# One conv-and-scan kernel on one Trainium2 core: the convolution along W from F(2,3) to F(4,3), worked in units of two slabs

## Chip, cores and metric

The kernel runs on one core of a Trainium2 chip. The time is the device time of one execution in microseconds (us), the median of several executions. The engines are TensorE (PE; its weight loads are PEld), VectorE (DVE), ScalarE (ACT), GpSimd (POOL) and SyncE (SP), which here only issues DMAs. Each runs its own list of instructions in order, and semaphores join them.

## What is computed

The input is `x` of 16 images, 128 channels, 64 by 64. The reference, cut to what matters:

```python
v  = round(clip(layernorm_c(x) * input_factor, -1, 1) * 127) / 127 * 0.6
fv = v + 0.1 * v**3                                   # zero-padded 3x3 patches of it
for i in range(3): outs[i] = conv3x3(fv, g_pos[i] - g_neg[i])
adc  = lambda y: clip(round(y * 0.01 * 256) / 256, -16, 16)
mem  = adc(outs[2]) + 4*adc(outs[0]) + 2*adc(outs[1]) + 1*adc(outs[2])
t    = x + mem * output_factor + bias
wx   = batchnorm(layernorm_t(t) @ W.T)                # over all tokens
y_n  = sigmoid(wx_n + y_(n-1) @ V.T)                  # a scan over 4096 positions
out  = t + y
```

## The kernel before

`phase1` makes `t` and `wx` for 64 slabs, four to an image; a slab is 128 channels by 1024 positions (32 rows of W by 32 columns). `phase2` does the batch norm and the scan in windows streamed from DRAM. The change is in `phase1`, and in one prefetched window less for `phase2`.

The three weight sets are convolved along W by the Winograd form F(2,3): two outputs from four transformed inputs ("components", `COMPS = 4`), with the three taps of the other direction summed in the accumulators. Inputs and weights are split into a high and a low float16 part, so a component of a slab is 9 matmuls of 128x512 (3 taps by high*high, low*high, high*low; `conv`, L898 to L918). A slab is 3 x 4 x 9 = 108 matmuls.

The engines run a software pipeline in steps, one slab a step (`Step`, `run`; steps 2 to 57 in a loop of eight). In step g:

- DVE and ACT prepare slab g+5: statistics (`stats_x`, `means_x`, `reciprocal_x`), `normalise` on ACT, three quantising operations on DVE (`clip_low`, `clip_high`, `dac_round`), transposes on PE (`transpose_q`, L853), `square` on ACT, `cubic` on DVE (L722).
- POOL forms the four input components of slab g+4 (`diff`, L380), ACT their high parts (`high_parts`, L478), POOL their low parts (L388).
- PE convolves slab g in twelve components (`conv`); ACT copies the first out of PSUM (`copy_m1`), DVE makes the two outputs (`m2_sums`, `even_w`, `odd_w`), ACT rounds (`adc_round`, L438), DVE clips and sums (`adc_clip` L675, `adc_sum` L681).
- The tail of slab g-1: `scale_out` on ACT, `residual` on DVE, then on PE the transposes of `t` (`transpose_t`), the product with W (`times_w`) and its transpose (`transpose_w`), with statistics on DVE (`stats_t`, `means_t`, `reciprocal_t`, `bn_tile`) and scaling and copies on ACT (`std_t`, `w_normalise`, `copy_wx`).

The order is written out by hand for each engine: `step` of DVE (L769), of ACT (L508), and `BETWEEN` on PE (L922), which puts the tail's PE work between components. `transpose_q` and `transpose_t` share one PSUM bank (`ln_bank`), so `transpose_q` waits until the DVE has read both halves of the transposed `t` (`t_stats`, L856).

## Time and profile before

| | us |
|---|---|
| median of 3 runs (2200.43 to 2203.35) | 2202.15 |
| the profiled execution | 2202.05 |
| its span, first to last instruction | 2200.2 |
| PE busy in the span | 2032.9 |
| DVE busy | 1714.2 |
| ACT busy | 1276.6 |
| POOL busy | 826.6 |

A busy PE is not one at its peak, because matmuls overlap: their pace is read from the distance between starts. Times of other engines are durations; two that follow each other on one engine overlap by some 0.1 us. "idle before, releaser" is how long an engine stood and what ended it.

### The profile page before, as it was taken

The page shows a single profiled execution, that of the slowest core. Times are in us where ns is not written, and L with a number is a line of the kernel's source. Part 1 is how long each engine was busy: PE and PEld are TensorE (multiplying, and loading weights), DVE is VectorE, ACT ScalarE, POOL GpSimd, SP SyncE. Part 2 cuts the span into 40 slices and gives each one's busy share as a digit, 9 for nine tenths or more (in the row PEclk, how much of TensorE's full clock was granted, in tenths as well). Part 3 has the DMA queues.
Part 4 walks back from the last instruction along what each step waited for, and adds up shares of the span by engine and source line. Part 5 has one row for each costly group of instructions (what it writes and reads, how often), then busy time and mean ns, then how long its engine had stood idle before and what let it go on. Part 6 is the DMA issues. An engine that isn't in the chain of part 4 may idle for free. (4 is left out here: it accounts for less than half of the span.)

```text
span 2200.2 us, 35430 instructions
## 1 busy us (share of the span) xinstructions
PE 2032.9 (92%) x10626; PEld 1122.9 (51%) x10626; DVE 1714.2 (78%) x4458; ACT 1276.6 (58%) x2699; POOL 826.6 (38%) x555
## 2 busy tenths in 40 slices
PE   0399999999999999999999999999999999968895
PEld 0145555455545554555455545555455555557784
DVE  7678887888878887888788878887888876667785
ACT  3556655555555665555555556655555553368895
POOL 5633333333333333333233333333333330006666
PEclk9999999999999999999999999999999999989997
DMA  4022222222222221222222222222222213367998
GB/s 171 10 65 62 70 66 78 77 77 78 78 78 78 77 62 56 77 78 77 79 77 77 77 76 63 66 67 78 77 77 77 68 58 120 111 269 312 409 385 347
DMA packets 95168, 241.20 MB, mean 110 GB/s; under 512 B 5728, under 2 KB 72160, under 8 KB 88544
## 3 DMA queue, kind: packets, MB, share of 16 engines
q1 hardware_dynamic: 94944, 238.57, 30.7%
q8 instruction: 96, 1.57, 0.3%
q14 instruction: 128, 1.05, 0.2%
HBM read 137.89 MB, written 100.66 MB: 108 GB/s over the span
## 5 line engine op out<-in xcount | busy, mean ns | idle before, releaser
L915 PE MATMUL bank<-arena,Uh 128*128 128x512 f16 x3456 | 1185.2, 388 | 6.6 <-POOL arena L388 4.8
L380 POOL TENSOR_TENSOR arena<-arena 128x510 f32<-128x510 f32 (+1 forms) x256 | 319.8, 1280 | 702.9 <-DVE arena L729 695.7
L915 PEld LDWEIGHTS bank<-arena,Uh 128*128 128x128 f16 x3456 | 338.5, 98 | 425.1 <-issue 11.3
L442 ACT ACTIVATE Y<-Y,round_col,cs_col 128x1024 f32<-128x1024 f32 x192 | 237.4, 1237 | 524.7 <-DVE Y L669 524.7
L915 PE MATMUL bank<-arena,Ul 128*128 128x512 f16 x1152 | 447.4, 388 | 0.0
L915 PE MATMUL bank<-H,Ul 128*128 128x512 f16 x1152 | 446.9, 388 | 0.0
L915 PE MATMUL bank<-H,Uh 128*128 128x512 f16 x1152 | 446.9, 388 | 0.0
L678 DVE TENSOR_SCALAR Y<-Y 128x1024 f32<-128x1024 f32 x192 | 168.2, 876 | 145.5 <-ACT Y L442 142.7
L388 POOL TENSOR_TENSOR arena<-arena,H 128x510 f16<-128x510 f32 (+1 forms) x128 | 174.4, 1384 | 219.4 <-ACT H L487 219.3
L388 POOL TENSOR_TENSOR arena<-arena 128x510 f16<-128x510 f32 (+1 forms) x128 | 181.9, 1442 | 181.6 <-ACT arena L487 181.6
L1130 POOL TENSOR_TENSOR arena<-arena,y_w 128x2048 f32<-128x2048 f32 x32 | 145.1, 4546 | 243.5 <-ACT y_w L1151 233.9
L1260 PE MATMUL zp<-y_w,vt 128*128 128x128 f32 x1152 | 203.3, 327 | 33.3 <-ACT y_w L1151 25.1
L669 DVE TENSOR_TENSOR Y<-arena,bank 128x512 f32<-128x512 f32 x192 | 130.9, 682 | 126.7 <-PE bank L915 126.7
L429 ACT ACTIVATE arena<-arena,nm_x,rs_x 128x128 f32<-128x128 f32 x512 | 203.9, 480 | 38.8 <-DVE nm_x L639 38.8
L1151 ACT ACTIVATE y_w<-z,shift 128x128 f32<-128x128 f32 x576 | 193.2, 395 | 34.3 <-DVE z L1188 21.0
L1260 PEld LDWEIGHTS zp<-y_w,vt 128*128 128x128 f32 x1152 | 177.0, 201 | 59.7 <-ACT y_w L1151 32.2
L451 ACT ACTIVATE wn<-bank,rs_t 128x128 f32<-128x128 f32 x512 | 145.9, 368 | 82.5 <-DVE rs_t L644 82.5
L915 PEld LDWEIGHTS bank<-arena,Ul 128*128 128x128 f16 x1152 | 112.8, 98 | 124.5 <-issue 0.6
L915 PEld LDWEIGHTS bank<-H,Ul 128*128 128x128 f16 x1152 | 112.7, 98 | 124.4
L915 PEld LDWEIGHTS bank<-H,Uh 128*128 128x128 f16 x1152 | 112.9, 98 | 122.2
L664 DVE TENSOR_TENSOR Y<-arena,bank 128x512 f32<-128x512 f32 x192 | 129.7, 676 | 34.7 <-PE bank L915 34.1
L458 ACT ACTIVATE arena<-arena,bias_col,so_col 128x1024 f32<-128x1024 f32 x64 | 79.4, 1241 | 127.4 <-DVE arena L688 127.4
(88 smaller groups left out, 2528.2 us busy)
## 6 DMA issues: line engine op xcount, KB each, us to landing
arena<-in_x_tok SPq DMA_DIRECT2D x64, 512.0 KB, 6.2
arena<-in_x SPq DMA_DIRECT2D x64, 512.0 KB, 5.1
t_scratch<-t_buf SPq DMA_DIRECT2D x64, 512.0 KB, 3.3
wx_scratch<-wx_buf SPq DMA_DIRECT2D x64, 512.0 KB, 5.9
out<-arena SPq DMA_DIRECT2D x16, 2048.0 KB, 19.5
arena<-t_scratch SPq DMA_DIRECT2D x15, 2048.0 KB, 15.4
wx_w<-wx_scratch SPq DMA_DIRECT2D x6, 2048.0 KB, 21.0
arena<-wx_scratch SPq DMA_DIRECT2D x6, 2048.0 KB, 15.2
```

The costliest lines, as they stand in the source:

```text
L380: nc.gpsimd.tensor_tensor(diff[:, c, 0:n, :], a, b, op).then_inc(s["diff_ready"], 1)
L388: nc.gpsimd.tensor_tensor(L[img][place], diff[:, c, 0:n, :], H[img][place], ALU.subtract)\
L429: last = nc.scalar.activation(q[:, tile_cols(k)], x_tok_cols(st, k), ACT.Identity, bias=nm_x[:, k:k + 1], scale=rs_x[:, k:k + 1])
L442: nc.scalar.activation(yi, yi, ACT.Identity, bias=round_col[:, i:i + 1], scale=cs_col[:, i:i + 1]).then_inc(s["adc_rounded"], 1)
L451: last = nc.scalar.activation(wn[:, t, k, :], wt_bank[t][:, tile_cols(k)], ACT.Copy, scale=rs_t[:, t, k:k + 1])
L664: nc.vector.tensor_tensor(Y[:, i, :, 0, :], half(s_sum), half(conv_bank[2]), ALU.add)\
L669: nc.vector.tensor_tensor(Y[:, i, :, 1, :], half(s_dif), half(conv_bank[3]), ALU.subtract)\
L678: nc.vector.tensor_scalar(flat(i), flat(i), (ROUND - QCLIP) * w, (ROUND + QCLIP) * w, ALU.max, ALU.min)\
L915: last = nc.tensor.matmul(out_, weights[:, c, g, tap, :], moving[place], start=(n == 0), stop=(n == 3 * TAPS - 1))
L1130: last = nc.gpsimd.tensor_tensor(tt, tt, yy, ALU.add)
L1151: nc.scalar.activation(y_w[:, slot, g * GI:(g + 1) * GI, jj, :], z[:, g, jj % 2, :, :], ACT.Sigmoid, bias=shift[:, 0:1]).then_inc(y_ready[ ...
L1260: nc.tensor.matmul(cols(zp[g][jj % 2]), vt[:, :], prev_y(slot, jj, g), start=True, stop=True)\
```

## The change

Along W the form is now F(4,3): four outputs from six components, on 16 quads of rows. Two slabs that share the same columns are one unit, so a component of a set is 9 matmuls of 128x512 for two slabs: 162 matmuls a unit where 216 stood. Of the output transform, the sum of components 1 and 2, the sum of 3 and 4, and the adding of components 0 and 5 are done by accumulating in PSUM; for the last two, DVE first writes its part of the output into the bank (`w0`, `w3` in `outputs`), and the matmuls add to it. A set has two banks, `bank_a` and `bank_b`, of which there are two pairs; `bank_c` holds one difference. `wt_bank` is one bank instead of two.

A step is still a slab, and two steps are a unit: half 0 (even g) and half 1 (odd g), each with an order of its own on every engine. Each half has nine components. The clip of the ADC and the residual go from DVE to POOL; DVE's three quantising operations become two; the scale of input and the additions for F(4,3) spread over DVE (`inner_parts`), POOL (`differences`, `products`) and ACT (`scaled_differences`). ACT rounds components 0 and 5 straight from PSUM. The tail comes two steps later (slab g-3). `x_buf` and `x_tok_buf` have two places instead of four, and the window `t` 0 is no longer loaded ahead of `phase2`.

The core of the diff; what it names besides is `dac_low` and `dac_high` (one DVE operation each), `difference_12`, `sum_1` (2048 elements a partition) and `sum_2` (1024, twice).

```diff
-COMPS = 4
+COMPS = 6
...
+            def differences(st):
+                q0, q1 = quads(st)
+                n = (q1 - q0) * 4 * K
+                st.slabs(pool, "wide_ready", 5)
+                st.slabs(pool, "m34_ready", 4)
+                st.slabs(pool, "m05_ready", 4)
+                first = q0 * 4 * K
+                nc.gpsimd.tensor_tensor(D[:, 0:n], wide[:, first + 2 * K:first + 2 * K + n], wide[:, first:first + n],
+                                        ALU.subtract).then_inc(s["diff_ready"], 1)
...
+                st.slabs(pool, "lo_ready", 4, 3)
+                nc.gpsimd.tensor_tensor(F[:, 1, 0:n], pq[:, :, 1], pq[:, :, 0], ALU.add)
+                nc.gpsimd.tensor_tensor(F[:, 2, 0:n], pq[:, :, 1], pq[:, :, 0], ALU.subtract).then_inc(s["m12_ready"], 1)
+                st.slabs(pool, "diff_ready", 5)
+                st.slabs(pool, "o2_ready", 5)
+                nc.gpsimd.tensor_tensor(F[:, 3, 0:n], dd[:, :, 2], oo, ALU.add)
+                nc.gpsimd.tensor_tensor(F[:, 4, 0:n], dd[:, :, 2], oo, ALU.subtract).then_inc(s["m34_ready"], 1)
+                st.slabs(pool, "d4_ready", 5)
+                nc.gpsimd.tensor_tensor(F[:, 0:6:5, 0:n].rearrange("c m q k -> c q m k"), dd[:, :, 2:4], dd4, ALU.subtract)\
+                    .then_inc(s["m05_ready"], 1)
+
+            def low_parts(st, n):
+                img, p, cols, comps, (q0, q1) = place_of(st, n)
...
+            def adc_clip(st, k):
+                i = k % SETS
+                w = SET_ORDER[i][1]
+                nc.gpsimd.tensor_scalar(y_set(i), y_set(i), (ROUND + QCLIP) * w, (ROUND - QCLIP) * w, ALU.min, ALU.max)\
+                    .then_inc(s["clipped"], 1)
...
+                if st.half == 0:
+                    if st.transform:
+                        scaled_differences(st)
+                    if st.conv:
+                        copy_m1(st, 0)
+                    if st.transform:
+                        high_parts(st, 0)
+                    if last.tail:
+                        copy_wx(last, 1)
+                    if st.conv:
+                        copy_m3(st, 0)
+                    if st.transform:
+                        high_parts(st, 1)
+                    if st.prep:
+                        std_x(st)
+                        normalise(st)
+                    if st.conv:
+                        copy_sum(st, 0)
+                    if st.finish:
+                        round_inner(st, -1)
+                        round_outer(st, -1, 0)
+                        round_outer(st, -1, 3)
+                    if st.transform:
+                        high_parts(st, 2)
+                    if st.tail:
+                        std_t(st, 0)
+                        w_normalise(st, 0)
+                    if st.conv:
+                        copy_m1(st, 1)
+                    if st.tail:
+                        std_t(st, 1)
+                    if st.finish:
+                        scale_out(st, 0)
+                    if st.conv:
+                        copy_m3(st, 1)
+                    if st.tail:
+                        w_normalise(st, 1)
+                        copy_wx(st, 0)
+                    if st.prep:
+                        square(st)
+                    if st.finish:
+                        scale_out(st, 1)
...
+                else:
+                    if st.conv:
+                        copy_sum(st, 1)
+                    if st.transform:
+                        scaled_differences(st)
+                    if st.conv:
+                        round_inner(st, 0)
+                        round_outer(st, 0, 0)
+                    if st.transform:
+                        high_parts(st, 0)
+                    if last.tail:
+                        copy_wx(last, 1)
+                    if st.prep:
+                        std_x(st)
+                    if st.conv:
+                        round_outer(st, 0, 3)
+                    if st.transform:
+                        high_parts(st, 1)
+                    if st.prep:
+                        normalise(st)
+                    if st.transform:
+                        high_parts(st, 2)
+                    if st.conv:
+                        copy_m1(st, 2)
+                    if st.tail:
+                        std_t(st, 0)
+                    if st.conv:
+                        copy_m3(st, 2)
+                    if st.tail:
+                        w_normalise(st, 0)
+                    if st.conv:
+                        round_inner(st, 1)
+                        copy_sum(st, 2)
+                        round_outer(st, 1, 0)
+                    if st.tail:
+                        std_t(st, 1)
+                        w_normalise(st, 1)
+                    if st.conv:
+                        round_outer(st, 1, 3)
+                    if st.tail:
+                        copy_wx(st, 0)
+                    if st.prep:
+                        square(st)
...
+            def outputs(st, k):
+                i = k % SETS
+                a, b = bank_a[pair_of(st, k)][:, :], bank_b[pair_of(st, k)][:, :]
+                st.sets(dve, "M4_done", k + 1)
+                st.sets(dve, "D_done", k + 1)
+                nc.vector.tensor_tensor(a, S_s, b, ALU.add).then_inc(s["w0_done"], 1)
+                st.sets(dve, "m3_copied", k + 1)
...
+                nc.vector.scalar_tensor_tensor(out=Y[:, i, :, 2, :], in0=by_k(b), scalar=4.0, in1=by_k(S_s),
+                                               op0=ALU.mult, op1=ALU.add).then_inc(s["y2_done"], 1)
+                st.sets(dve, "d_done", k + 1)
+                nc.vector.scalar_tensor_tensor(out=Y[:, i, :, 1, :], in0=by_k(d), scalar=2.0, in1=by_k(bank_c[:, :]),
+                                               op0=ALU.mult, op1=ALU.add).then_inc(s["y1_done"], 1)
+                st.sets(dve, "y2_done", k + 1)
+                nc.vector.scalar_tensor_tensor(out=b, in0=d, scalar=8.0, in1=bank_c[:, :], op0=ALU.mult, op1=ALU.add)\
+                    .then_inc(s["w3_done"], 1)
...
+                    if st.finish:
+                        outputs(st, -1)
+                    if st.prep:
+                        stats_x(st)
+                        await_stats_x(st)
+                    if last.tail:
+                        bn_tile(last, 0)
+                    if st.prep:
+                        means_x()
+                    if st.finish:
+                        sum_1(st)
+                    if st.prep:
+                        reciprocal_x(st)
+                    if st.conv:
+                        difference_12(st, 0)
+                    if last.tail:
+                        bn_tile(last, 1)
+                    if st.tail:
+                        stats_t(st, 0)
+                        await_stats_t(st, 0)
+                    if st.prep:
+                        dac_low(st)
+                    if st.tail:
+                        means_t(0)
+                    if st.prep:
+                        dac_high(st)
+                    if st.tail:
+                        reciprocal_t(st, 0)
+                    if st.conv:
+                        outputs(st, 0)
+                    if st.tail:
+                        stats_t(st, 1)
+                        await_stats_t(st, 1)
+                    if st.finish:
+                        sum_2(st, 0)
+                    if st.tail:
+                        means_t(1)
+                        reciprocal_t(st, 1)
+                    if st.finish:
+                        sum_2(st, 1)
+                    if st.prep:
+                        cubic(st)
+                else:
+                    if st.prep:
+                        stats_x(st)
+                    if st.conv:
+                        difference_12(st, 1)
+                    if st.prep:
+                        await_stats_x(st)
+                    if last.tail:
+                        bn_tile(last, 0)
+                    if st.prep:
+                        means_x()
+                    if last.tail:
+                        bn_tile(last, 1)
+                    if st.prep:
+                        reciprocal_x(st)
+                    if st.conv:
+                        outputs(st, 1)
+                    if st.tail:
+                        stats_t(st, 0)
+                        await_stats_t(st, 0)
+                    if st.prep:
+                        dac_low(st)
+                    if st.tail:
+                        means_t(0)
+                    if st.prep:
+                        dac_high(st)
+                    if st.tail:
+                        reciprocal_t(st, 0)
+                        stats_t(st, 1)
+                        await_stats_t(st, 1)
+                    if st.conv:
+                        difference_12(st, 2)
+                    if st.tail:
+                        means_t(1)
+                        reciprocal_t(st, 1)
+                    if st.prep:
+                        cubic(st)
 
             run(dve, step)
...
+                st.slabs(pe, "dac_ready", 6)
+                st.slabs(pe, "wide_ready", 5)
                 if st.tail:
-                    st.wait(pe, "t_stats", 2, 0)
+                    st.slabs(pe, "t_stats", -2, 2)
...
+            HALVES = [[(m1, 0), (m3, 0), (m2, 0), (m0, -1), (m5, -1), (m4, 0), (m1, 1), (m3, 1), (m2, 1)],
+                      [(m0, 0), (m5, 0), (m4, 1), (m1, 2), (m3, 2), (m2, 2), (m0, 1), (m5, 1), (m4, 2)]]
...
+                    if j == 1 and last.tail:
+                        transpose_w(last, 1)
+                    if j == 4 and st.tail:
+                        transpose_t(st, 0)
+                    if j == 5 and st.tail:
+                        times_w(st, 0)
+                    if j == 6 and st.tail:
+                        transpose_t(st, 1)
+                    if j == 7 and st.prep:
+                        transpose_q(st)
+                    if j == 8 and st.tail:
+                        times_w(st, 1)
+                        transpose_w(st, 0)
+                    if st.conv if k >= 0 else st.finish:
+                        what(st, k)
```

## Rows read from the trace of the kernel before

**Rows 1.** The page, part 1: busy time, share of the span, instructions of each engine.

```profile
PE 2032.9 (92%) x10626; PEld 1122.9 (51%) x10626; DVE 1714.2 (78%) x4458; ACT 1276.6 (58%) x2699; POOL 826.6 (38%) x555
```

**Rows 2.** Busy time by stretch: stretch, length, each engine, granted clock, DMA share, GB/s.

```profile
1200.00:1600.00 400.00, 394.13 (x2050) 203.25 (x2048) 321.95 (x838) 229.65 (x454) 143.22 (x110) 1.00 0.22 73
...
2000.00:2200.00 200.00, 158.29 (x904) 137.46 (x903) 146.03 (x457) 151.56 (x455) 133.27 (x31) 0.90 0.94 384
```

**Rows 3.** Timeline of PE in one step: start, duration, operation, count, idle before.

```profile
831.82 0.61 PE L858 MATMUL bank<-ident,arena 128*128 128x128 f16 x8
832.27 1.11 PE L885 MATMUL bank<-wct,t_buf 128*128 128x128 f32 x8
833.21 0.38 PE L915 MATMUL bank<-arena,Uh 128*128 128x512 f16 x1
...
835.24 0.60 PE L892 MATMUL bank<-ident,wn 128*128 128x128 f32 x4
```

**Rows 4.** One line, 400 to 1600 us: ns least, median, greatest; first and last start.

```profile
L729 DVE SCALAR_TENSOR_TENSOR arena<-arena,bank x42: 1187/1191/1193, 402.7 to 1586.4; 128x1024 f32<-128x1024 f32 x42
```

**Rows 5.** Timeline of DVE, from 809 to 831 us.

```profile
809.75 1.63 DVE L611 BATCH_NORM_STATS2 st_x<-arena 128x6 f32<-128x128 f32 x8
...
812.58 2.12 DVE L688 SCALAR_TENSOR_TENSOR arena<-Y 128x1024 f32<-128x1024 f32 x1
814.63 0.68 DVE L655 TENSOR_TENSOR arena<-m1s,bank 128x512 f32<-128x512 f32 x1
815.23 0.67 DVE L656 TENSOR_TENSOR arena<-m1s,bank 128x512 f32<-128x512 f32 x1
...
822.63 1.33 DVE L678 TENSOR_SCALAR Y<-Y 128x1024 f32<-128x1024 f32 x1 [1.97 <-ACT Y L442]
...
825.74 0.68 DVE L712 TENSOR_SCALAR arena<-arena 128x1024 f32<-128x1024 f32 x1
826.35 0.88 DVE L617 BATCH_NORM_STATS2 st_t<-bank 128x6 f32<-128x128 f32 x4
...
831.05 1.23 DVE L688 SCALAR_TENSOR_TENSOR Y<-Y 128x1024 f32<-128x1024 f32 x1
```

**Rows 6.** Timeline of ACT, from 817 to 833 us.

```profile
817.12 3.19 ACT L429 ACTIVATE arena<-arena,nm_x,rs_x 128x128 f32<-128x128 f32 x8 [0.47 <-DVE nm_x L639]
820.21 1.25 ACT L487 ACTIVATE H<-arena 128x578 f16<-128x578 f32 x2
821.36 1.23 ACT L442 ACTIVATE Y<-Y,round_col,cs_col 128x1024 f32<-128x1024 f32 x1
822.50 0.58 ACT L436 ACTIVATE m1s<-bank 128x512 f32<-128x512 f32 x1
...
831.54 1.14 ACT L451 ACTIVATE wn<-bank,rs_t 128x128 f32<-128x128 f32 x4 [0.59 <-DVE rs_t L644]
832.56 1.04 ACT L465 ACTIVATE arena<-bank 128x1024 f32<-128x1024 f16 x1
```

**Rows 7.** Timeline of POOL, at the start and in the steady part.

```profile
9.93 3.83 POOL L358 MEMSET arena<- 128x4488 f32 x1
...
820.96 2.45 POOL L388 TENSOR_TENSOR arena<-arena,H 128x578 f16<-128x578 f32 x2 [5.11 <-ACT H L487]
835.10 4.63 POOL L380 TENSOR_TENSOR arena<-arena 128x510 f32<-128x510 f32 x4 [11.69 <-DVE arena L729]
```

**Rows 8.** PE and its granted clock in phase2, around a stop.

```profile
1978.56 7.68 PE L1260 MATMUL zp<-y_w,vt 128*128 128x128 f32 x39 [2.19 <-DVE y_w L1209]
...
1980.00:1982.00 2.00, 2.00 (x10) 2.00 (x10) 1.37 (x5) 1.53 (x5) 0.00 (x0) 0.50 0.00 0
```

**Rows 9.** PE's first and last conv row, and the first DMA of phase2.

```profile
92.39 0.58 PE L915 MATMUL bank<-arena,Uh 128*128 128x512 f16 x1 [4.83 <-POOL arena L388]
...
1928.75 0.38 PE L915 MATMUL bank<-arena,Uh 128*128 128x512 f16 x1
...
1948.47 0.36 SPq L1041 DMA_DIRECT2D vt<-in_v_t  x1
```

More of the change, by code:

```diff
@@ L211, in __init__ @@
                 self.g0, self.i = g0, i
-                self.conv = g0 >= 0 and (i is not None or g0 < SLABS)
-                self.tail = g0 >= 1 and (i is not None or g0 <= SLABS)
-                self.prep = g0 + 5 >= 0 and (i is not None or g0 + 5 < SLABS)
-                self.transform = g0 + 4 >= 0 and (i is not None or g0 + 4 < SLABS)
+                loop = i is not None
+                self.unit, self.half = g0 // 2, g0 % 2
+                self.conv = g0 >= 0 and (loop or g0 < SLABS)
@@ L382, in step @@
-                if part == 0:
-                    st.wait(pool, "conv_done", 12, 0)
-                for c in range(COMPS):
-                    img = ((st.g0 + 4) // 4) % 2
-                    place = (slice(None), p, c, slice(q0, q1), slice(None))
-                    st.wait(pool, "hi_ready", 4, 16 + c + 1)
-                    nc.gpsimd.tensor_tensor(L[img][place], diff[:, c, 0:n, :], H[img][place], ALU.subtract)\
-                        .then_inc(s["lo_ready"], 1)
+                if st.transform:
+                    differences(st)
+                    products(st)
@@ new lines, in std_x, with normalise @@
+            def std_x(st):
+                st.slabs(act, "mv_ready", 6)
+                nc.scalar.activation(sd_x[:, :], mv_x[:, :, 1], ACT.Sqrt, bias=eps_col[:, 0:1]).then_inc(s["std_ready"], 1)
+            def normalise(st):
+                st.slabs(act, "nm_ready", 6)
+                st.slabs(act, "dac_ready", 5)
+                for k in range(TOKS):
+                    last = nc.scalar.activation(q[:, tile_cols(k)], x_tok_cols(st, k), ACT.Identity,
+                                                bias=nm_x[:, k:k + 1], scale=rk_x[:, k:k + 1])
+                last.then_inc(s["x_normed"], 1)
@@ L612, in stats_x, with await_stats_x @@
                 last.then_inc(s["x_stats"], 1)
-            def stats_t(st, t):
-                st.wait(dve, "tT_ready", 2, -2 + t + 1)
-                for k in range(4):
-                    last = nc.vector.bn_stats(st_t[:, t, k, :], ln_bank[:, tile_cols(k)])
-                last.then_inc(s["t_stats"], 1)
-            def await_sums(st, sums, per, off):
-                st.wait(dve, sums, per, off)
+            def await_stats_x(st):
+                st.slabs(dve, "x_stats", 6)
             def means_x():
@@ L629, in means_t, with stats_t, await_stats_t @@
+            def stats_t(st, t):
+                st.slabs(dve, "tT_ready", -3, 2, t + 1)
+                for k in range(4):
+                    last = nc.vector.bn_stats(st_t[:, t, k, :], ln_bank[:, tile_cols(k)])
+                last.then_inc(s["t_stats"], 1)
+            def await_stats_t(st, t):
+                st.slabs(dve, "t_stats", -3, 2, t + 1)
             def means_t(t):
@@ new lines, in component @@
+            def component(st, k, c, bank, first):
+                unit = st.unit if k >= 0 else st.unit - 1
+                img, p = (unit // 2) % 2, unit % 2
+                g = SET_ORDER[k % SETS][0]
+                n = 0
+                for tap, row_p, k0 in TAP_PLACE[p]:
+                    moving = [part[img][:, row_p, c, :, k0:k0 + K] for part in (H, L)]
+                    for weights, data in ((Uh, moving[0]), (Ul, moving[0]), (Uh, moving[1])):
+                        ins = nc.tensor.matmul(by_k(bank[pair_of(st, k)][:, :]), weights[:, c, g, tap, :], data,
+                                               start=first and n == 0, stop=n == 3 * TAPS - 1,
+                                               skip_group_check=True)
+                        n += 1
+                return ins
```

895 lines of the change are left out of this document (429 added, 466 removed).

## The prediction

> **What bounds the kernel now.** I read the busy times first. PE is busy for 2032.9 us of the span, DVE for 1714.2 [rows 1]. By stretch, from 1200 to 1600 us PE is busy for 394 of 400 us at a granted clock of 1.00, which is 2.4 GHz, DVE for 322, ACT for 230, POOL for 143 [rows 2]. So `phase1` is bound by PE; `phase2` is not: there the DMAs are at 0.94 and PE at 158 of 200 [rows 2]. Next the pace. Nine matmuls of 128x512 and nothing else lie between 833.21 and 835.24, so a component takes 2.03 us; `transpose_q` takes 0.45, half a `times_w` 0.94 [rows 3]; half a `transpose_t` or a `transpose_w`, four float32 transposes of the same 512 columns, I take at 0.45 too. A slab is 12 x 2.03 + 0.45 + 2 x 0.94 + 4 x 0.45 = 28.5. `cubic` runs once a slab, and its first and last start give (1586.4 - 402.7) / 41 = 28.9 [rows 4]. PE is thus the whole of the period. From the conv's first matmul at 92.4 to its end near 1929 are 1837 us; `phase2` issues its first DMA at 1948.5, 19 us later, and lasts 252 [rows 9].
>
> **The change: PE.** A slab loses three of its twelve components: 9 x 2.03 + 4.1 = 22.4, say 22.8 with the gap of 0.4 that stands between 28.5 and 28.9. A unit is then 45.6. That would be the new period if nothing else ended later, so the question is whether the other engines' orders fit into 45.6.
>
> **By sums they do.** DVE, a unit: 18 transform operations of 512 at 0.60 (distance of starts of the two operations at 814.63) and about 2 x 10 of the rest: 38 or less before contention, with no clip and no residual any more. ACT has about 37. POOL has two tensor operations of the size of 1024 (2.27 ns an element, from 4.63 us for four of 510 [rows 7]), eight of 256, two of 512, six low parts of 512 at 1.2, the residuals of 1024 and three clips: 31 to 39. The clip on POOL stands in no row; a memset there takes 3.83 / 4488 = 0.85 ns an element, a two-input operation 2.27 [rows 7], so 2048 elements cost 1.75 to 4.65. I take 3, midway, since it has one input but also reads.
>
> **By waits they do not.** I follow the chain of a unit from one `cubic` to the next but one; each link is a wait in the diff or the next place in an engine's own order.
>
> Half 0. DVE goes from `cubic` to `inner_parts` 0.65, `outputs` of the last unit's third set 5 x 0.60 = 3.0, `stats_x` 1.63, one `bn_tile` 0.6 [rows 5], `means_x` 0.64 (eight operations on 6 elements, a mean of the small ones, where the eight of `stats_x` on 128 take 1.63), `sum_1` 2.2 (2048 elements, from 1.23 for 1024 [rows 5]), and the reciprocals 0.5: 9.2. ACT can then `normalise`, 3.2, and only behind it copies the sum, 0.5 [rows 6]: 12.9. DVE stood for that; now `difference_12` 0.6, `bn_tile` 0.6, `stats_t` 0.88, `dac_low` and `dac_high` 0.6 each (the 0.68 row less the overlap), `means_t` and a reciprocal 0.4, `outputs` of the first set 3.0, the second `stats_t` 0.9 [rows 5]: 20.5. Only now may PE run `transpose_q` (the `t_stats` wait), with `m3` of the second set queued behind it, then `times_w`: 0.45 + 2.03 + 0.94 + 0.1: 24.0. ACT: `w_normalise` 1.14, `copy_wx` 0.5, `square` 1.04 [rows 6]: 26.7. `cubic` 1.2 [rows 4]: 27.9. Against it, PE has 22.8 in this half.
>
> Half 1. POOL's `differences` of 1152 elements wait for `cubic`: 2.6. ACT then does, in order, the two scaled copies 1.0, `round_inner` 1.15, `round_outer` 0.7, high part 0.6, `copy_wx` 0.5, `std_x` 0.2, `round_outer` 0.7, high part 0.6, `normalise` 3.15, high part 0.6, `copy_m1` 0.6 = 9.8 [rows 6]. PE has waited with `m2` of the third set: `m2` 2.03, `transpose_t` 0.45, `m0` 2.03, `transpose_q` 0.45, `m5` 2.03, `times_w` 0.94 = 7.9 [rows 3]. ACT: `w_normalise`, `round_outer`, `copy_wx`, `square` 3.4; `cubic` 1.2. Together 24.9.
>
> The floor is 52.8 a unit, 26.4 a slab. Some twenty hand-offs between engines and the loop's turns I put at 0.9 in all (an allowance): 53.7. Two sizes are not in the rows. DVE's writes into PSUM (`w0`, `w3`, `difference_12`) take the SBUF price, 0.60. `round_outer` is a 512 copy (0.58) with two pointer operands, which add about 0.17 by the 1024 row against the 578 ones [rows 6].
>
> **Contention.** The same sum of 1024 takes 1.23 alone and 2.12 beside a POOL operation, and an operation with one input and two constants 0.68 alone and 1.33 beside one [rows 5]. `sum_1` is two lengths of the first, and POOL is in its products and low parts then: between 0 and +1.8, I take 1.0, as POOL ends before it does. `inner_parts` starts together with POOL's `differences`, and the two `dac` operations lie beside the last low part or the clip: between 0 and +1.9, I take +0.9. So 55.6.
>
> **The clock.** PE now stands in every half 0, waiting for `stats_t` before `transpose_t` 1 and again before `transpose_q`: PE has 45.6 of work in 55.6, so some 10 us of standing, of which 6 or 7 are in these two places. In `phase2` a stop of 2.19 us was followed by a granted clock of 0.50, 1.2 GHz, from 1980 to 1982 [rows 8]. What lies behind the second wait on the chain is 3.4 us of PE work: between 0 and +3.4 a unit. I take +1.0, nearer to none, because the first stop may let the clock fall and rise again before the second ends. So 56.6 a unit, 28.3 a slab. The Trainium skill, TensorE: Matmul & The Clock Gate, section HAM oscillation, speaks against this change: matmuls in bursts with waits between them pay for a cold clock again in every burst. By the row alone the sum is 55.6 to 59.0 a unit, by that rule it is at the upper end, which is rival 1; no row here shows conv work after such a wait.
>
> **The other edits.** The clip of the third set on POOL starts about 16.5 after `cubic` and ends by 19.5 at 3 us; `sum_2` wants it at 20.5, so it is hidden, and costs up to 0.7 at 4.65. POOL's last clip of half 1 can delay the next `differences` by 1 to 3; they have that slack in half 0, behind `sum_1`. Of SP's queue, `x_tok` in two places is asked for a whole step ahead and `x` likewise: hidden; at a step below 10 us they would not be. The start has six weight components instead of four to split on ACT and DVE and nine memsets on POOL, and each step waits for its own `cubic`; I put the first matmul at 102 instead of 92 (between 96 and 110). The end has two more steps without conv work: rounding, clip, sum, residual and two tails in a row, 36 us instead of 19 (32 to 42). The `t` window that is no longer prefetched is 1.9 MB; DMAs are the bound of `phase2` [rows 2], but not at once: +3 (0 to 5).
>
> **The sum, for the profiled execution** (2202.05, at the median of the runs): the first two slabs have neither tail nor third set, 2 x 20; the last five have no preparation and so no `transpose_q` wait, 5 x 22.6 at PE's pace; between lie 57 slabs or 28.5 units, 28.5 x 56.6 = 1613. With 102 + 40 + 113 + 1613 + 36 + 252 + 3 + 1.85 that is **2160 us**, 1.9% less than now.
>
> **Rivals.**
> 1. The clock falls at each wait of half 0 and the 3.4 us of PE work behind it run at 1.2 GHz. Then a unit is 55.6 + 3.4 = 59.0 and the time is 548 + 28.5 x 59.0 = 2230, slower. It decides from (2202 - 548) / 28.5 = 58.0 a unit, that is from 2.4 us lost a unit. For it speaks the stop of 2.19 us [rows 8], against it that the conv's work between the waits is dense, and dense work holds 1.00 [rows 2].
> 2. The chain runs bare: POOL is out of the way and the clock stays, 53.7 a unit: 548 + 1530 = 2078. For it: POOL is at 31 to 39 of 55. Against it: it starts together with `inner_parts`.
> 3. The waits are met early and PE stays the bound, 45.6 a unit: 548 + 1300 = 1848. Against it stands every link above; it needs DVE to pass `outputs` of the first set while ACT still normalises, which its order forbids.
> 4. POOL becomes the bound: clips of 4.65 and all contention, some 47 a unit, is still under the chain. Late low parts and `differences` can add 2 to the unit, 58.6: 548 + 1670 = 2218.
>
> **How the numbers follow.** Forecast (2110 to 2195) 0.55; bare chain or nearly (under 2110) 0.20; cold clock, alone or with POOL 0.20; PE-bound 0.02; something worse 0.03. The bounds of the unknown costs give 52.8 (no hand-off, no contention, no clock) to 53.7 + 1.8 + 1.9 + 3.4 = 60.8 a unit, 2053 to 2281; leaving out one in ten on either side, the range is 2075 to 2215. This kernel can be told from no change at about 0.2%, 4.4 us. Faster 0.77, same 0.06, slower 0.17.
>
> **What would show it.** In the profile after: conv matmuls 5184 instead of 6912; two starts of `cubic` 56 apart by twos, half 0 longer than half 1; PE busy near 80% in the steady part, its idle time before `transpose_q` and `transpose_t` ended by DVE's `stats_t`, 6 us a unit; DVE idle before `difference_12` for some 3.5 us, ended by ACT; no clip on DVE; the granted clock below 1.00 in half 0 if rival 1 bears. The forecast is wrong if the idle time before `transpose_q` is small (rival 3), if POOL ends the waits, or if DVE's PSUM writes or POOL's clip are priced far off.

## The result and the profile after

The changed kernel takes 2288.8 us, the median of four runs (2287.9 to 2289.7), against 2202.1 in the runs of before beside it: a ratio of 1.0394 [1.0376, 1.0412], slower by 3.9%. The forecast was 2160 in a range of 2075 to 2215, so the time is above the range; it is even above 2281, the time with all the prediction's upper bounds taken together. The kernel after keeps the names of its operations, at new lines: `cubic` is L784, `rk_x` and `nm_x` (the two small operations of `reciprocal_x`) L762 and L763, `normalise` L477, `stats_t` L847, the conv's matmuls L1028.

The page, part 1, and the steady part (columns as in [rows 1, 2]), then `cubic` over the same stretch as [rows 4]:

```profile
PE 1769.5 (77%) x8898; PEld 992.7 (43%) x8898; DVE 1476.5 (65%) x4052; ACT 1345.1 (59%) x2954; POOL 1184.0 (52%) x787
...
400.00:1600.00 1200.00, 962.60 (x4722) 497.59 (x4721) 767.08 (x2091) 695.52 (x1444) 628.83 (x449) 0.92 0.21 69
...
L784 DVE SCALAR_TENSOR_TENSOR arena<-arena,bank x40: 1220/1222/1223, 399.7 to 1598.8; 128x1024 f32<-128x1024 f32 x40
```

The matmuls that were taken out were worth 3 x 2.03 x 64 = 390 us, but PE is busy only 263 us less, because some of the others now run slowly: the granted clock, 1.00 in [rows 2], is 0.92 on average. No engine takes the place of the bound: PE is at 0.80, DVE at 0.64, POOL at 0.52. From the first to the last start of `cubic` are 39 halves, a mean of 30.7, where [rows 4] gave 28.9. Half 0 takes 31.82 and half 1 29.61 on average, so a unit takes 61.43; the forecast was 56.6.

By parts, after against forecast: the first conv matmul comes at 115.5 (102), from there to the last conv matmul's end near 2014.0 are 1898.5 us (40 + 1613 + 113 = 1766), to the first DMA of `phase2` 30.5 (36), and `phase2` takes 243.4 (252 + 3). That is +13.5, +132.5, -5.5 and -11.6, in all +128.9. The steady part alone has 28.5 x 4.83 = +138. So the question is what put 4.83 us into a unit.

Three views of one unit answer it. First DVE and POOL in half 1, around the reciprocals:

```profile
931.59 0.69 DVE L866 BATCH_NORM_STATS2 bn_sums<-arena 128x512 f32 x1 [3.24 <-ACT arena L576]
932.20 0.18 DVE L760 RECIPROCAL rs_x<-sd_x 128x8 f32<-128x8 f32 x1
932.42 1.85 DVE L762 TENSOR_SCALAR rk_x<-rs_x,kf_col 128x8 f32<-128x8 f32 x1
934.18 1.28 DVE L763 SCALAR_TENSOR_TENSOR nm_x<-mv_x,kf_col,rs_x 128x8 f32<-128x8 f32 x1
...
931.88 2.35 POOL L415 TENSOR_TENSOR arena<-arena 128x1024 f32<-128x1024 f32 x1
934.20 1.23 POOL L393 TENSOR_TENSOR L<-arena,H 128x576 f16<-128x576 f32 x1
...
935.50 3.19 ACT L477 ACTIVATE arena<-arena,nm_x,rk_x 128x128 f32<-128x128 f32 x8 [2.62 <-DVE nm_x L763]
```

Two operations on eight columns take 1.85 and 1.28 us, and each ends where a POOL instruction ends: `rk_x` at 934.27 with the residual (934.23), `nm_x` at 935.46 with the low part (935.43). ACT stands 2.62 for them. Second, PE's four longest stops of the unit:

```profile
896.84 0.39 PE L1028 MATMUL bank<-arena,Uh 128*128 128x512 f16 x1 [2.23 <-ACT arena L514]
...
909.02 0.93 PE L999 MATMUL bank<-ident,arena 128*128 128x128 f32 x4 [2.75 <-DVE st_t L847]
...
915.24 0.62 PE L986 MATMUL bank<-ident,arena 128*128 128x128 f16 x8 [1.91 <-DVE st_t L847]
...
939.79 0.46 PE L1028 MATMUL bank<-arena,Uh 128*128 128x512 f16 x1 [3.88 <-ACT arena L514]
```

Third, PE's busy time, granted clock, DMA share and GB/s behind the last three of them:

```profile
910.00:912.00 2.00, 2.00 (x6) 0.50 0.00 0
...
916.00:918.00 2.00, 2.00 (x7) 0.52 0.00 0
918.00:920.00 2.00, 2.00 (x11) 0.62 0.00 0
...
940.00:942.00 2.00, 2.00 (x6) 0.50 0.88 253
942.00:944.00 2.00, 2.00 (x9) 0.65 1.07 402
944.00:946.00 2.00, 2.00 (x13) 1.00 0.28 115
```

The second and the third stop were forecast, at 6 or 7 us together; they are 4.66. The one of 2.23 before `m2` of the first set and the one of 3.88 before `m2` of the third set, behind ACT's late `normalise`, were not priced as stops. A clock of 0.50 is 1.2 GHz. The nine matmuls of `m3` lie between `transpose_q` (915.24 and 0.45) and `times_w`, which starts at 919.15: 3.46 us, where [rows 3] has 2.03.

### The profile page after: what moved, and what is told of

It reads as the page before. It is cut to its first block and busy times, and to the rows that moved or that the text cites. A ratio compares the mean times of both kernels' runs of the same rounds, so it can differ in the third digit from the quotient of the medians.

```text
span 2287.9 us, 31655 instructions
## 1 busy us (share of the span) xinstructions
PE 1769.5 (77%) x8898; PEld 992.7 (43%) x8898; DVE 1476.5 (65%) x4052; ACT 1345.1 (59%) x2954; POOL 1184.0 (52%) x787
## 3 DMA queue, kind: packets, MB, share of 16 engines
q1 hardware_dynamic: 94800, 238.57, 28.9%
q8 instruction: 78, 1.28, 0.2%
## 5 line engine op out<-in xcount | busy, mean ns | idle before, releaser
L1028 PE MATMUL bank<-arena,Uh 128*128 128x512 f16 x1728 | 607.7, 414 | 113.1 <-ACT arena L514 89.5
L1028 PE MATMUL bank<-H,Uh 128*128 128x512 f16 x864 | 353.2, 409 | 100.7 <-ACT arena L514 79.3
L1028 PE MATMUL bank<-arena,Ul 128*128 128x512 f16 x864 | 356.9, 413 | 0.0
L1028 PE MATMUL bank<-H,Ul 128*128 128x512 f16 x864 | 354.2, 410 | 0.0
L1028 PE MATMUL bank<-L,Uh 128*128 128x512 f16 x864 | 353.9, 410 | 0.0
L1028 PEld LDWEIGHTS bank<-arena,Uh 128*128 128x128 f16 x1728 | 179.2, 104 | 344.7 <-ACT arena L514 100.9
L477 ACT ACTIVATE arena<-arena,nm_x,rk_x 128x128 f32<-128x128 f32 x512 | 203.8, 480 | 175.7 <-DVE nm_x L763 175.7
L393 POOL TENSOR_TENSOR L<-arena,H 128x448 f16<-128x448 f32 (+1 forms) x96 | 138.5, 1450 | 299.4 <-ACT arena L540 190.7
L393 POOL TENSOR_TENSOR arena<-arena 128x448 f16<-128x448 f32 (+1 forms) x96 | 126.2, 1323 | 302.1 <-ACT arena L540 180.0
L784 DVE SCALAR_TENSOR_TENSOR arena<-arena,bank 128x1024 f32<-128x1024 f32 x64 | 78.2, 1222 | 289.5 <-ACT arena L484 289.5
L361 POOL TENSOR_TENSOR arena<-arena 128x896 f32<-128x896 f32 x64 | 180.5, 2821 | 123.9 <-DVE arena L784 116.9
L415 POOL TENSOR_TENSOR arena<-arena 128x1024 f32<-128x1024 f32 x64 | 150.8, 2356 | 170.7 <-ACT arena L553 170.7
L405 POOL TENSOR_SCALAR arena<-arena 128x2048 f32<-128x2048 f32 x96 | 189.7, 1976 | 57.7 <-ACT arena L540 28.6
L540 ACT ACTIVATE arena<-bank,round_col,cs_col 128x512 f32<-128x512 f32 x192 | 145.5, 773 | 65.4 <-PE bank L1028 65.4
L1028 PEld LDWEIGHTS bank<-H,Uh 128*128 128x128 f16 x864 | 88.9, 103 | 207.7 <-ACT arena L514 89.2
L847 DVE BATCH_NORM_STATS2 st_t<-bank 128x6 f32<-128x128 f32 x512 | 112.6, 280 | 96.3 <-PE bank L999 96.3
L986 PE MATMUL bank<-ident,arena 128*128 128x128 f16 x512 | 42.2, 229 | 163.4 <-DVE arena L774 114.6
```

The lines of the kernel that those rows point to most:

```text
L361: nc.gpsimd.tensor_tensor(D[:, 0:n], wide[:, first + 2 * K:first + 2 * K + n], wide[:, first:first + n], ALU.subtract).then_inc(s["diff_re ...
L393: nc.gpsimd.tensor_tensor(L[img][:, p, comps, q0:q1, cols], F[:, comps, 0:q1 - q0, :], H[img][:, p, comps, q0:q1, cols], ALU.subtract).the ...
L405: nc.gpsimd.tensor_scalar(y_set(i), y_set(i), (ROUND + QCLIP) * w, (ROUND - QCLIP) * w, ALU.min, ALU.max)\
L415: nc.gpsimd.tensor_tensor(t_buf[:, half, :], y_slab(2, half), x_buf[:, half, :], ALU.add)\
L477: last = nc.scalar.activation(q[:, tile_cols(k)], x_tok_cols(st, k), ACT.Identity, bias=nm_x[:, k:k + 1], scale=rk_x[:, k:k + 1])
L540: nc.scalar.activation(Y[:, i, :, row, :], by_k(bank[pair_of(st, k)][:, :]), ACT.Identity, bias=round_col[:, i:i + 1], scale=cs_col[:, i:i ...
```

## The experiments

Theory **lock**: a DVE operation of a certain form stands until the POOL instruction that is running has ended, and that sits on the chain in half 1. Theory **clock**: PE's stops let the granted clock fall, and what follows is on the chain (rival 1 of the prediction). Theory **order**: the chain's links are where the prediction has them, above all ACT's copies behind `normalise`, and moving them moves the time. Each starts from the changed kernel. The times are medians; ratios are to the kernel before. The edits are shortened: conditions such as `if st.conv:` and semaphore increments are left out, and `...` marks longer cuts.

### The residual in eight pieces

```diff
-nc.gpsimd.tensor_tensor(t_buf[:, half, :], y_slab(2, half), x_buf[:, half, :], ALU.add)
+for j in range(8 if half == 1 else 1):   # columns j*n to (j+1)*n
+    last = nc.gpsimd.tensor_tensor(t_buf[:, half, cols], y_slab(2, half)[:, cols], x_buf[:, half, cols], ALU.add)
```

> POOL's residual of the second slab (one sum of 1024 columns, 2.35 us, during which DVE's rk_x of 8 columns takes 1.85 us) is issued as eight sums of 128 columns; nothing else is changed. Theory 'DVE stands until the POOL instruction that is running has ended': rk_x and nm_x of half 1 take at most 0.5 us each instead of 1.85 and 1.28, ACT's normalise stands 2.3 us less, a unit falls from 61.5 to about 59.2, the time by 29 x 2.3 = 67 us to about 2222 (2210 to 2240). Rival 'two engines share a bandwidth': the same bytes move, rk_x and nm_x stay at 1.85 and 1.28, 2288 within 6. The clock theory expects no change from this edit either.

2176.9 us, 0.9884 [0.9868, 0.9901]: 112 us less from one instruction cut up, below the range expected and below the kernel before. DVE and POOL at that place, then PE's stop before `m2` of the third set, and the clock (columns as above) around the end of that stop:

```profile
884.13 0.36 DVE L767 TENSOR_SCALAR rk_x<-rs_x,kf_col 128x8 f32<-128x8 f32 x1
884.40 0.49 DVE L768 SCALAR_TENSOR_TENSOR nm_x<-mv_x,kf_col,rs_x 128x8 f32<-128x8 f32 x1
...
883.58 3.37 POOL L419 TENSOR_TENSOR arena<-arena 128x128 f32<-128x128 f32 x8
...
889.23 0.39 PE L1033 MATMUL bank<-arena,Uh 128*128 128x512 f16 x1 [1.61 <-ACT arena L519]
...
888.00:890.00 2.00, 0.77 (x4) 1.00 0.41 92
890.00:892.00 2.00, 2.00 (x13) 1.00 0.99 310
```

POOL moves the same bytes, in 3.37 us instead of 2.35, and the two small operations fall from 3.13 to 0.85. So they don't share a bandwidth: they wait for the end of one instruction. The gain is larger than expected because the stop of 3.88 fell to 1.61, and the clock stayed at 1.00 behind it. Half 1 went from 29.61 to 25.70; half 0 is 31.74 on average, though it now varies from 30.3 to 33.1.

### The reciprocals earlier

In half 1, ACT's `std_x` goes ahead of `round_inner`, and DVE's `reciprocal_x` ahead of the second `bn_tile`.

> Half 1 alone: ACT's std_x goes ahead of round_inner, and DVE's reciprocals ahead of the second bn_tile, so that rk_x and nm_x lie beside POOL's products of 288 columns (0.78 us each) and are done some 3 us before ACT comes to normalise. Theory 'the wait for nm_x is what half 1 lost': the 2.6 us that ACT stands before normalise go, rk_x and nm_x take under 0.9 us each, a unit falls to about 58.9 and the time by 29 x 2.6 = 75 us to about 2213 (2200 to 2235). Rival 'the clock alone made it slower': PE's stops stay, 2288 within 10.

2168.2 us, 0.9845 [0.9829, 0.9861], below the range expected too. `rk_x` and `nm_x` take 0.77 and 0.82 beside products of 0.80, ACT goes on to `normalise` without a stop, half 1 falls to 25.25. A second way thus gives the same, and again more than the 2.6 us. Half 0 shows the lock at another place. DVE and POOL behind `cubic`, which ends at 952.01:

```profile
954.12 1.05 DVE L797 SCALAR_TENSOR_TENSOR arena<-arena 128x448 f32<-128x448 f32 x1 [2.11 <-issue]
...
950.75 1.90 POOL L405 TENSOR_SCALAR arena<-arena 128x2048 f32<-128x2048 f32 x1
952.61 2.08 POOL L361 TENSOR_TENSOR arena<-arena 128x896 f32<-128x896 f32 x1
```

`inner_parts` stood for the clip and then for `differences`, which was next; it ends at 955.17, 0.48 after `differences`. "issue" is what the page calls a time in which nothing is waited for that it can see.

This is not new here. In the changed kernel one half 0 in four has it, with a stand of 2.1 to 2.4 us; in the others `inner_parts` follows `cubic` at once and takes about 1.09. The former take 31.43, the latter 31.95. One of the former, DVE and then POOL:

```profile
522.79 1.22 DVE L784 SCALAR_TENSOR_TENSOR arena<-arena,bank 128x1024 f32<-128x1024 f32 x1 [5.44 <-ACT arena L484]
526.44 0.75 DVE L797 SCALAR_TENSOR_TENSOR arena<-arena 128x448 f32<-128x448 f32 x1 [2.42 <-issue]
...
524.62 2.08 POOL L361 TENSOR_TENSOR arena<-arena 128x896 f32<-128x896 f32 x1
```

Why POOL comes first in just these halves is not shown.

### PE's stops filled

```diff
+def keep_busy(st, n):
+    ... nc.tensor.matmul(wc_bank[:, :], ident16[:, :], comp_weights(Uh, 0)[:, 0:TILE], start=True, stop=True)  # n times
```

> PE's stops are filled: 10 matmuls of 128x512 on constants before the second transpose_t of half 0, 7 before its transpose_q, 16 before m2 of the third set, all into a bank that is then free and is overwritten afterwards; their results go nowhere. At 0.213 us each they take 2.1, 1.5 and 3.4 us of stops of 2.75, 1.91 and 3.88 us. Clock theory: the granted clock stays at 1.00 in the steady part, the m3 behind transpose_q takes 2.03 us instead of 3.45 and the work from m2 of the third set to times_w 7.9 instead of 9.5; a unit falls by 3.0 us to 58.5, the time by 29 x 3.0 = 87 us to about 2202 (2195 to 2230). Rival 'the clock's fall is paid out of other waits': within 10 of 2288, or above where the filling is late.

2220.9 us, 1.0082 [1.0066, 1.0099], inside the range expected. The clock of the steady part is 0.97, half 1 falls from 29.61 to 27.95: 1.66 for the clock alone, with the wait for `nm_x` still in it. One half 1 of the changed kernel and one of this run (columns as in [rows 2]):

```profile
923.04:952.67 29.63, 24.48 (x125) 12.82 (x124) 16.59 (x50) 18.84 (x38) 15.45 (x12) 0.94 0.29 94
...
894.61:922.57 27.96, 26.28 (x141) 13.85 (x140) 16.57 (x50) 18.71 (x38) 15.44 (x12) 1.00 0.35 114
```

Half 0 comes in three kinds: 30.3 in ten of 21 halves, 31.4 in five, and 32.0 in six. `transpose_q` (L986) and the `times_w` behind it (L1006), first in a half of 31.96 and then in one of 30.26:

```profile
828.62 0.62 PE L986 MATMUL bank<-ident,arena 128*128 128x128 f16 x8 [2.08 <-DVE st_t L847]
...
832.18 1.56 PE L1006 MATMUL bank<-wct,arena 128*128 128x128 f32 x8
...
888.46 0.62 PE L986 MATMUL bank<-ident,arena 128*128 128x128 f16 x8 [1.23 <-DVE st_t L847]
...
890.89 1.05 PE L1006 MATMUL bank<-wct,arena 128*128 128x128 f32 x8
```

From the one to the other are 3.5 to 4.1 us in the halves of 32.0 and 2.44 in those of 30.3: that is the slow clock. In those of 31.4 they are 2.44 as well, but `transpose_q` itself starts 25.27 us behind `cubic` instead of 24.16: these are the halves in which `inner_parts` stands, and the filling can't help them. 2288 without a change, as the rival had it, is out.

### Lock and clock together

The residual in pieces, and filling with 10, 7 and 6 matmuls, then with 12, 16 and 6.

> The residual in eight pieces and PE's stops filled (10, 7 and, before m2 of the third set, 6 matmuls on constants) at once: this asks whether lock and clock add up to the miss. Splitting alone gives 57.6 a unit, in which half 0 still holds 1.4 to 1.7 us of slow clock. Theory 'lock 2.3 and clock 3.2 are the whole miss': a unit of 56.0, close to the 55.6 that the chain gave without a clock term; the time 2177 - 29 x 1.6 = 2131 (2115 to 2145). If something else is in the miss, the unit stays at 57 or more, 2160 or more.

2171.6 us, 0.9858 [0.9842, 0.9875]: the expectation failed. A unit is 57.3, where the expectation had put "something else is in the miss". Half 1 is at 25.70, as with the pieces alone. In half 0 PE, warm, came to `transpose_q` earlier, stood 2.07 us there all the same, and `m3` behind it ran slow in most units. So the filling missed its purpose in half 0 rather than tested it.

> The residual in eight pieces and the filling, now with 12 matmuls ahead of the second transpose_t and 16 ahead of transpose_q in half 0: with 7 there PE, warm, came earlier and still stood 2.07 us ahead of transpose_q, and m3 behind it ran slow again. Theory 'the rest of half 0 is the clock': the stop falls below 0.5 us, the granted clock of the steady part goes to 0.99 or 1.00, m3 behind transpose_q takes 2.03 us, half 0 goes from 31.5 to 30.2, a unit to 55.9, the time to about 2135 (2115 to 2150). Rival 'half 0 is set elsewhere': a granted clock of 0.99 and the time stays at 2171 within 10.

2160.2 us, 0.9815 [0.9799, 0.9832], better, but above the range, and only just outside what the rival asked for (2171 within 10). So the halves must decide. The clock is 0.99, half 1 25.69. Half 0 is 30.3 in eight halves, 31.2 in nine and 31.4 in five. One of each kind:

```profile
833.59:863.86 30.27, 27.76 (x147) 14.35 (x146) 22.83 (x58) 16.57 (x37) 17.35 (x13) 1.00 0.10 35
...
889.56:920.80 31.24, 29.01 (x147) 14.91 (x146) 22.88 (x57) 16.85 (x37) 17.41 (x13) 0.95 0.11 39
...
946.50:977.94 31.44, 28.84 (x151) 14.87 (x152) 21.96 (x58) 16.67 (x37) 15.00 (x13) 1.00 0.10 36
```

The first two at the stop of 2.23 us before `m2` of the first set, which I had not filled (columns as in the views of PE above):

```profile
839.30 0.39 PE L1033 MATMUL bank<-arena,Uh 128*128 128x512 f16 x1 [2.23 <-ACT arena L519]
...
839.00:841.00 2.00, 1.70 (x8) 1.00 0.00 0
841.00:843.00 2.00, 2.00 (x10) 1.00 0.74 262
...
895.27 0.39 PE L1033 MATMUL bank<-H,Uh 128*128 128x512 f16 x1 [2.23 <-ACT arena L519]
...
895.00:897.00 2.00, 1.73 (x5) 0.66 0.00 0
897.00:899.00 2.00, 2.00 (x6) 0.50 0.74 262
```

The same stop was once followed by a clock of 1.00 and once by 0.66 and 0.50. In the first case `cubic` comes after 30.27 us, in the second after 31.24, since PE, late by then, ran the 16 matmuls past the end of `stats_t`. The halves of 31.4 have a clock of 1.00 too; in them `inner_parts` stands 1.9 to 2.4 us, so the rival has a share. Without slow clock and without that stand a half 0 takes 30.3, and a unit 25.69 + 30.31 = 56.0.

### The copies ahead of normalise

```diff
+copy_sum(st, 0)      # half 0
 std_x(st)
 normalise(st)
-copy_sum(st, 0)
...
+copy_m1(st, 2)       # half 1
 normalise(st)
 high_parts(st, 2)
-copy_m1(st, 2)
```

> ACT copies the sum of the first set ahead of normalise in half 0, and m1 of the third set ahead of normalise in half 1; nothing else is changed. Chain theory: DVE's 3.8 us before difference_12 move behind it and become shorter, stats_t, transpose_t and transpose_q of half 0 come 3 us earlier; PE's 3.9 us before m2 of the third set go; a unit falls by 6 to 7 us to about 55, the time to about 2110 (2085 to 2160), below the kernel before. Rival 'the same work only stands elsewhere' (transpose_q waits for dac either way, behind normalise): the gain is at most the copies' own 0.6 us a half, 2255 or more. Clock theory: the granted clock of the steady part rises from 0.91 because PE's stops are shorter.

2132.4 us, 0.9692 [0.9676, 0.9708], within the range. A unit is 55.56, the clock 0.97. Half 1 falls to 25.56 although ACT still stands 2.11 for `nm_x`: with the copy out of the way PE doesn't wait for that `normalise` any more until `transpose_q`. Rival "it only stands elsewhere" is out.

With the early reciprocals added:

> The early reciprocals of half 1 and the two early copies together. If the wait for nm_x is still in the way with the copies early (ACT stands 2.1 us before normalise there), it goes, of which PE passes on 1.5: a unit falls from 55.5 to 54, the time to about 2088 (2065 to 2115). Rival 'each of the two edits removes the same stop': no more than the copies alone, 2132 within 10.

2102.5 us, 0.9545 [0.9530, 0.9561]; half 1 falls further to 24.33. Half 0 is at 30.30 (30.00 without them): there `transpose_q` still waits.

### The second stats_t ahead of outputs

```diff
-outputs(st, 0)
 stats_t(st, 1)
 await_stats_t(st, 1)
+outputs(st, 0)
```

> In half 0 DVE's second stats_t goes ahead of outputs of the first set; nothing else is changed. Chain theory, by the link 'outputs 3.0, then stats_t, only then transpose_q': stats_t ends at about 21.1 after cubic instead of 24.1, PE is with m1 of the second set until about 22.2, so transpose_q starts 1.9 us earlier and its stop of 1.91 us goes; with the stop the slow m3 behind it (3.45 instead of 2.03) becomes about 0.9 faster: 2.8 us a unit, 29 x 2.8 = 81, about 2208 (2190 to 2235). If the chain alone counts and the clock stays low, 1.9 a unit, 2234. Rival 'the lock at nm_x in half 1 is all': within 10 of 2288.

2223.1 us, 1.0104 [1.0087, 1.0121], within the range: PE goes to `transpose_q` without a stop, and half 0 is 30.32. This is the link that the prediction named ("only now may PE run `transpose_q`"). But half 0 gives 1.50 us of the 2.8 expected. The other 1.10 come from half 1, which the edit doesn't touch: it is 28.51 on average and 27.95 in 15 of 21 units, in most of which PE's stop before `m2` of the third set is 2.2 us with a clock of 1.00 behind it. That the total came out is thus in part luck.

### A better order, in three steps

First everything above that concerns order, with `sum_1` put ahead of `outputs`:

> The edits of both early reciprocals and early copies, and in half 0 DVE's second stats_t ahead of outputs of the first set, and sum_1 taken from before the reciprocals to directly ahead of those outputs. Chain theory: in half 0 nm_x comes 2.7 us earlier, difference_12 and stats_t right behind it, transpose_q only as PE comes to it; half 0 falls from 30 to about 24.5, half 1 stays near 24: a unit of 48.6 near PE's own 45.6, the time about 1935 (1900 to 2000). Rival 'DVE and POOL hold each other up at the new places' (sum_1 and outputs beside POOL's low parts and clip): half 0 at 27 or more, 2010 or more.

2128.5 us, 0.9660 [0.9636, 0.9684]: 26 us more than without the last two moves, and where the rival had it (2010 or more). `sum_1`, beside other POOL work at its new place, takes 3.1 to 4.0 us instead of 2.77, so the rival has a share. ACT in half 0 shows the larger wait:

```profile
898.36 0.30 ACT L558 ACTIVATE sd_t<-mv_t,eps_col 128x4 f32<-128x4 f32 x1 [5.93 <-DVE mv_t L855]
```

I had moved `stats_t` and left `means_t`, which now lay behind `sum_1`, `outputs` and `sum_2`. ACT's `w_normalise`, on which PE's `transpose_w` and then `cubic` wait, stands behind that `std_t`. So `means_t` goes ahead too; in the same run the first half of `sum_2` goes ahead, and `sum_1` goes back to directly behind the reciprocals:

> The early reciprocals and early copies, sum_1 directly behind the reciprocals of half 0, and there stats_t, the first half of sum_2, means_t and the reciprocal of the second tile all ahead of outputs of the first set. In the version with stats_t alone ahead, ACT stood 5.9 us for means_t, which still lay behind sum_1, outputs and sum_2 on DVE. Chain theory: that wait falls to below 1 us, half 0 from 30.1 to about 25.5, half 1 stays near 24.6, a unit of 50, 5.4 less; the time about 2128 - 29 x 5.4 = 1970 (1940 to 2030). Rival 'outputs behind it are late for PE's m0 and ACT's copy of m3, and half 1 gives it back': a unit of 53 or more, 2055 or more.

2035.0 us, 0.9240 [0.9225, 0.9256], just above the range; a unit is 52.4. What each of the three moves gave is not shown. Half 0 falls to 26.8, but half 1 goes up from 24.3 to 25.6, so the rival has a share here too. What was missed: `sum_2`, now earlier, stands 2.04 us until POOL's clip is done, and in half 1 PE stands 2.3 to 4.0 for ACT's `round_outer`, which lies behind the scaled copies and so behind POOL. The last step puts what PE waits for ahead of those copies:

```diff
+copy_m1(st, 0)                              # half 0
 scaled_differences(st)
-copy_m1(st, 0)
...
+round_inner(st, 0); round_outer(st, 0, 0)   # half 1
 scaled_differences(st)
-round_inner(st, 0); round_outer(st, 0, 0)
```

> The best order so far (2035 us), and ahead of ACT's two scaled copies, which wait 2.7 to 4.4 us for POOL's differences, the copy of m1 of the first set in half 0 and round_inner with the first round_outer in half 1. PE stood 2.2 us ahead of m2(0) and 3.3 us ahead of m1(2) for these. Theory 'every stop of PE of over 2 us also slows what follows': both stops go, the granted clock of the steady part rises from 0.94 to 0.98 or more, a unit falls from 52.2 to about 49.5, the time to about 1958 (1930 to 1995). Rival 'these stops lie beside DVE's own chain, which sets the halves': the clock rises but the time stays within 12 of 2035.

1949.5 us, 0.8856 [0.8841, 0.8870], as expected, with a unit of 49.4. The steady part of the two last kernels, the 2035 and then the 1950:

```profile
400.00:1600.00 1200.00, 1075.12 (x5555) 570.84 (x5554) 857.69 (x2444) 810.97 (x1695) 694.13 (x524) 0.94 0.24 81
```

```profile
400.00:1600.00 1200.00, 1092.60 (x5888) 583.09 (x5887) 935.29 (x2576) 859.32 (x1782) 749.05 (x555) 1.00 0.25 84
```

PE does 6% more matmuls in the same time and is busy only 17 us longer: the clock is at 1.00. How much of the 86 us is the clock and how much the order is not taken apart. Over the whole run PE is busy 387 us less than before, close to the 390 that the change takes out:

```profile
PE 1646.0 (85%) x8898; PEld 949.9 (49%) x8898; DVE 1468.3 (75%) x4052; ACT 1348.1 (69%) x2954; POOL 1143.8 (59%) x787
```

This is the change's arithmetic, with POOL's clip, in another order: 11.4% faster than before where the order given was 3.9% slower.

## Why the prediction was wrong

**The chain was right.** Every link that it lists is in the trace: DVE's 3.80 us before `difference_12` until ACT's copy of the sum, `stats_t` before `transpose_t` and `transpose_q`, half 0 longer than half 1, 5184 conv matmuls. Without its clock term it gave 55.6 a unit; the runs give 56.0 where lock and slow clock are out. POOL's clip, bounded from 1.75 to 4.65 and taken at 3, takes 1.90 to 2.22, and `sum_2` didn't wait for it; `sum_1`, forecast at 3.2 with its contention, takes 2.77 in most units.

**The term that failed first is contention.** It was looked for where two long operations meet, at `sum_1` and the `dac` pair, and priced as a share of the operation's length. `reciprocal_x` was taken at 0.5 because it has eight columns. In half 1 it takes 3.3, as its price is what is left of the POOL instruction it meets. That is 2.26 us a unit (27.95 with the fill alone, 25.69 with the residual in pieces as well). The stand of `inner_parts` in one half 0 of four adds 0.28 on average: such a half takes 31.44 instead of 30.31 at a clock of 1.00. [rows 5] had the lock before the eyes, 1.33 for an operation of 0.68, but I read there a slower operation and not one that stood. The Trainium skill, SBUF — State Buffer, section Who interferes with whom, says that GpSimd and VectorE have one pair of ports to share, held for a whole instruction, and that an operation with two SBUF inputs or a `tensor_scalar` in a two-port mode can need it. The trace agrees: `rk_x` and `nm_x` stand (1.85 and 1.28 us), while the `outputs` operations, whose second input is in PSUM, take 0.67 to 0.68 beside POOL's `differences` and products, as in [rows 5]. That rule was not weighed, and it speaks against moving clip and residual onto POOL.

**The second is the clock's size.** Taken at +1.0, with +3.4 as the end of the range, it is about 2.9: 1.66 in half 1 (29.61 against 27.95) and 1.23 in half 0 (31.95 against 30.31, in three halves of four). Rival 1 thus was the mechanism, with more than half of it in a place that it didn't name: it knew only the 3.4 us behind `transpose_q` of half 0. In half 1 no stop was forecast, since PE's wait for `copy_m1` was entered as a link, 9.8 of ACT's work, and its length for PE not worked out. The argument "the first stop may let the clock fall and rise again before the second ends" was wrong in three halves of four: it fell, rose, and fell again behind the second. The Trainium skill, TensorE: Matmul & The Clock Gate, section HAM oscillation, had the direction right: its burst-and-wait pattern is what the stops above show, and the prediction took the lower end against it.

**The sum.** 56.6 + 2.26 + 0.28 (lock) + 1.9 (clock beyond the +1.0) = 61.0 of 61.43; the remaining 0.4 are not taken apart, but such as `differences` of 1152 columns, 3.20 where 2.6 were forecast, are in it. 28.5 x 4.83 = 138 is the miss. Break-even was put at 58.0 a unit, so by the prediction's own sum either error was enough to change the sign: 56.6 + 2.54 = 59.1 and 56.6 + 1.9 = 58.5. The runs agree: with lock and half 1's slow clock out, 57.4 and faster than before; with most of the slow clock out and the lock in, 59.0 and slower.

**The rest.** The start was put at 102 (96 to 110) and is 115.5. DVE's six `weights_low` take 10.42 in one row, and behind them lies the next slab's preparation, so its `transpose_q` comes only at 114.70, and the first conv matmul behind it. The end, 30.5, was forecast at 36. `phase2` was expected 3 us longer and is 8 shorter than before; its DMA share is 0.95 in the first 200 us against 0.90. No run takes that apart, and it stays open. Rivals 2 and 3 (bare chain, PE-bound) fell, as the stops are there. Rival 4 had POOL late with low parts and clips; POOL was not late, it was in the way.

## What to carry to other kernels

Before work goes to POOL, list the DVE operations beside it that have two SBUF inputs or are plain `tensor_scalar` forms, however small, and price each at what is left of the longest POOL instruction it can meet; cut that instruction up or move the small operation. Where an engine that works in order copies PSUM for others, put those copies ahead of the long work that nobody else waits for yet (`normalise`, scaled copies behind POOL): here the orders were worth 339 us (2288.8 to 1949.5), while the arithmetic took out 390 us of PE's work. Work out every stop of PE in us, not only those on the chain, since a clock at half speed behind it puts more onto the chain.

## What the runs showed of the hardware

- A DVE operation of eight columns took 1.85 us beside a POOL sum of 1024 and 0.36 beside the same sum in eight pieces. It works both ways: POOL's two low parts take 3.99 us where `sum_1` lies between them, 1.96 where it doesn't.
- Between two POOL instructions DVE does not always get its turn: `inner_parts` ran between the clip and `differences` in three halves of four, and stood up to 2.4 us until `differences` had ended in the fourth.
- The clock was 1.00 behind a stop of 1.61 us and 0.50 behind one of 3.88; behind stops of 2.23 us it was both, in the same run. A stop's length alone didn't tell which in these rows.
- A queue of eight POOL sums of 128 takes 3.37 us, one of 1024 2.35: some 0.15 us more for each further piece, part of it DVE's two operations in between.
